# Seeding the fused diagonal maximum, masking the scores on TensorE, and moving one subtraction to GpSimd

## The diff under test

Four things change, all in the middle stage.

1. For query tiles 4 to 7 the maximum over the first 512 keys is now taken before the one that ends at the diagonal, kept as float32 in `part`, and given to the fused instruction of the diagonal as its initial value. The separate minimum over both parts at the end of each pair of heads is gone.
2. GpSimd's `affine_select` on the eight diagonal blocks of each head is gone.
3. In its place each of the eight diagonal chunks of scores gets a second matmul into the same bank: the mask as weights, the identity as the moving operand of 128 columns.
4. The low half of the activations (`hT`) is subtracted on GpSimd, behind its first low half of the probabilities, and no longer on VectorE in slot 4.

```diff
-    MAXIMA = [(7, 1), (7, 0), (0, 0), (6, 1), (6, 0), (1, 0), (2, 0), (5, 0), (5, 1), (3, 0), (4, 0), (4, 1)]
+    MAXIMA = [(7, 0), (7, 1), (0, 0), (6, 0), (6, 1), (1, 0), (2, 0), (5, 0), (5, 1), (3, 0), (4, 0), (4, 1)]
...
                     last = pe.matmul(bank[:, 0:e - c], kT[0:STACK + 1, u, t * P:(t + 1) * P],
-                                     qT[0:STACK + 1, u, q, c:e], start=True, stop=True)
+                                     qT[0:STACK + 1, u, q, c:e], start=True, stop=c != t * P)
+                    if c == t * P:
+                        last = pe.matmul(bank[:, 0:P], maskb[:, BANK - P:BANK], ident[:, :], start=False, stop=True)
                     last.then_inc(sc_ready, 1)
...
+                least = part[:, e, t - BANK // P:t - BANK // P + 1] if t >= BANK // P else -MASKED
                 if width + c * BANK == (t + 1) * P:
-                    dve.tensor_tensor_reduce(found, found, maskb[:, BANK - width:BANK], -1.0, -MASKED, ALU.add, ALU.min,
+                    if c:
+                        dve.wait_ge(mx_taken, 2 * (NM * n + MAXIMA.index((t, 0))) + e + 1)
+                    dve.tensor_tensor_reduce(found, found, maskb[:, BANK - width:BANK], -1.0, least, ALU.add, ALU.min,
                                              shift[:, p, e, t:t + 1]).then_inc(mx_taken, 1)
                 else:
-                    dve.tensor_reduce(part[:, p, e, t - BANK // P:t - BANK // P + 1], found, AX_X, ALU.max, negate=True
-                                      ).then_inc(mx_taken, 1)
+                    dve.tensor_reduce(least, found, AX_X, ALU.max, negate=True).then_inc(mx_taken, 1)
             if k == NM - 1:
                 dve.wait_ge(mx_taken, 2 * NM * (n + 1))
-                dve.tensor_tensor(shift[:, p, :, BANK // P:ST], shift[:, p, :, BANK // P:ST], part[:, p, :, :],
-                                  ALU.min).then_inc(shift_done, 1)
-                dve.wait_ge(shift_done, n + 1)
...
-                dve.tensor_tensor(hT[0:wt, q, 1, :], h[0:wt, q, :], hT[0:wt, q, 0, :], ALU.subtract
-                                   ).then_inc(hlo_done, 1)
...
-                    if i == 4:
-                        hidden(*at(m, r, -1, R))
...
-                for t in tiles:
-                    first = [k for k, c in enumerate(SC) if c[0] == t][0]
-                    pool.wait_ge(exp_done, NC * head(m, r) + first + 1)
-                    block = probs[:, r % 2, START[t] + t * P:START[t] + (t + 1) * P]
-                    pool.affine_select(out=block, in_=block, pattern=[[1, P]], compare_op=ALU.is_ge, fill=0.0, base=0,
-                                       channel_multiplier=-1).then_inc(causal, 1)
-                pool.wait_ge(causal, 2 * (len(LOW) * head(m, r) + n + 1))
...
+                pool.tensor_tensor(hT[0:wt, q, 1, :], h[0:wt, q, :], hT[0:wt, q, 0, :], ALU.subtract
+                                   ).then_inc(hlo_done, 1)
...
                 low(m, r, 0)
                 lows(*at(m, r, -1, R), 7)
+                hidden(*at(m, r, -1, R))
...
-        shifts = [sb("shift", [P, 2, 2, ST], F16), sb("part", [P, 2, 2, ST - BANK // P], F16),
+        shifts = [sb("shift", [P, 2, 2, ST], F16), sb("part", [P, 2, ST - BANK // P], F32),
```

More of the change, by code:

```diff
@@ L767, with attend_and_expand @@
 ALL_ROUNDS = round_number(FTILES - 1, "d", 1) + 1
-def attend_and_expand(nc, ctx, small, last_high, drained, q_d, k_d, v_d, o_d, maskb, qT, kT, qk_loaded, vn, v_loaded, probs, p_lo, o, o_stored,
+def attend_and_expand(nc, ctx, small, last_high, drained, q_d, k_d, v_d, o_d, ident, maskb, qT, kT, qk_loaded, vn, v_loaded, probs, p_lo, o, o_stored,
                       qw_gu, qw_d, lanes, rows, xT, ht_d, wd_d, wo, w_in, w_loaded, w,
@@ L821, in attend_and_expand @@
         mx_taken = sem("mx_taken")
-        shift_done = sem("shift_done")
         shift_turned = sem("shift_turned")
@@ L826, in attend_and_expand @@
         exp_done = sem("exp_done")
-        causal = sem("causal")
         lo_done = sem("lo_done")
@@ L1439, in lows, with hidden @@
                         pool_low(pool, kind, n, j, u, number)
+            def hidden(m, r):
+                if not unit(m, r):
+                    return
+                j, _, t = unit(m, r)
+                wt, e, q = tile_width(j), count(m, r), r % 2
+                pool.wait_ge(hhi_done, e + 1)
+                pool.tensor_tensor(hT[0:wt, q, 1, :], h[0:wt, q, :], hT[0:wt, q, 0, :], ALU.subtract
+                                   ).then_inc(hlo_done, 1)
             def step(m, r):
@@ L2255, in build @@
         ahead, second, units_done, units_stored, tiles_stored = attend_and_expand(
-                          nc, ctx, shifts, last_high, drained, q_d, k_d, v_d, o_d, maskb, qT, kT, qk_loaded, vn, v_loaded, probs, p_lo, o,
+                          nc, ctx, shifts, last_high, drained, q_d, k_d, v_d, o_d, ident, maskb, qT, kT, qk_loaded, vn, v_loaded, probs, p_lo, o,
                           o_stored, qw_gu, qw_d, lanes, rows, xT, ht_d, wd_d, wo, wo_in,
```

## What the kernel has to compute

```python
def attn(x, wq, wk, wv, wo):
    q, k, v = rope(x @ wq), rope(x @ wk), x @ wv      # 32 heads of q, 8 of k and v, 32 wide
    scores = einsum('bqhd,bkhd->bhqk', q, k) / sqrt(32)
    scores = scores + triu(-inf, k=1)                 # the causal mask
    return einsum('bhqk,bkhd->bqhd', softmax(scores), v) @ wo

def ffn(x, ...):
    w_gu = dequant(qweight_gu, ...)                   # 1024 x 5504, rebuilt from 4-bit words
    gate, up = split(x @ w_gu)
    return (silu(gate) * up) @ dequant(qweight_down, ...)

xn = layernorm(x)
out = x + attn(xn) * silu(ffn(xn))
```

## The kernel as it stood

| what | before |
|---|---|
| median of 3 runs (lowest, highest) | 2226.7 us (2225.89, 2227.05) |
| the profiled execution, its own time | 2221.89 us |
| its span in the profile | 2220.2 us |
| TensorE (PE) busy | 2134.3 us, 96% |
| VectorE (DVE) busy | 1531.8 us, 69% |
| ScalarE (ACT) busy | 949.9 us, 43% |
| GpSimd (POOL) busy | 1492.9 us, 67% |
| granted TensorE clock | 1.00 |

### Profiler output for the unedited kernel

One profiled execution on the slowest core, in us unless ns is written; L12 is line 12 of the kernel. 1 busy time (PEld: TensorE's weight loads), 2 busy tenths in 40 slices (PEclk: granted clock), 3 DMA queues, 4 the chain that ended last, 5 costly groups with the idle time before them and its releaser, 6 DMA issues.

```text
span 2220.2 us, 38322 instructions
## 1 busy us (share of the span) xinstructions
PE 2134.3 (96%) x14592; PEld 1072.4 (48%) x14592; DVE 1531.8 (69%) x2576; ACT 949.9 (43%) x1646; POOL 1492.9 (67%) x1355
## 2 busy tenths in 40 slices
PE   7999999999999999999999999999999999999998
PEld 4555544445444554445544454444444444444444
DVE  5655767777777777777776776369868865555564
ACT  4333146656555655556555566323322221111211
POOL 4857699999999899999999999767720013333332
PEclk9999999999999999999999999999999999999999
DMA  7345213544465435654356443667559874333332
GB/s 207 100 98 132 63 51 82 97 82 91 96 101 96 75 95 100 101 91 79 91 100 104 85 81 83 101 169 234 159 167 327 271 262 165 109 109 109 109 112 92
DMA packets 295768, 270.54 MB, mean 122 GB/s; under 512 B 196540, under 2 KB 252342, under 8 KB 292512
## 3 DMA queue, kind: packets, MB, share of 16 engines
q1 hardware_dynamic: 283680, 225.81, 41.5%
q0 software_dynamic: 11904, 42.28, 7.7%
HBM read 177.09 MB, written 91.13 MB: 121 GB/s over the span
## 4 chain that ended last, share of the span: by engine, by line
PE 63%; POOL 12%; DVE 8%; issue 6%; ACT 4%; DMA 3%; SPq 3%; ACTq 0%; DVEq 0%; POOLq 0%
PE gu_ps L1135 18%; PE out_ps L1778 9%; PE qk_ps L714 9%; PE out_ps L1758 7%; PE dn_ps L1767 5%; PE dn_ps L1778 4%; POOL room L1433 4%; PE sc_ps L1076 3%; POOL stock L139 3%; PE mx_ps L1053 3%; DVE hT L1363 2%; PE v_ps L697 2%; POOL room L1428 2%; PE o_ps L1098 2%; SPq L934 2%
## 5 line engine op out<-in xcount | busy, mean ns | idle before, releaser
L1135 PE MATMUL gu_ps<-xT,wg 128*128 128x512 f16 x4128 | 974.8, 378 | 4.3 <-DVE h L1354 4.3
L1433 POOL TENSOR_TENSOR room<-room 128x1152 f16<-128x1152 f32 x256 | 550.1, 2149 | 28.4 <-ACT room L1186 10.1
L1135 PEld LDWEIGHTS gu_ps<-xT,wg 128*128 128x128 f16 x4128 | 368.5, 97 | 384.0 <-DVE h L1354 6.1
L1186 ACT ACTIVATE room<-sc_ps 128x512 f32<-128x512 f32 (+3 forms) x768 | 349.1, 489 | 448.5 <-PE sc_ps L1076 447.8
L2125 POOL TENSOR_TENSOR xT<-arena,xT 128x1024 f16<-128x1024 f32 x40 | 85.2, 2130 | 415.9 <-ACT xT L1893 415.9
L1270 DVE CUSTOM_DVE_ANT_0 mx_ps<-mx_ps,maskb 128x384 f32<-128x384 f32 (+3 forms) x512 | 241.9, 513 | 154.6 <-PE mx_ps L1053 153.9
L1076 PE MATMUL sc_ps<-arena 97*128 97x512 f16 (+3 forms) x768 | 210.1, 327 | 27.2 <-DMA arena<-shT 19.5
L1053 PE MATMUL mx_ps<-arena 96*128 96x512 f16 (+3 forms) x768 | 194.4, 326 | 35.1 <-DVE part L1273 17.8
L1428 POOL TENSOR_SCALAR_AFFINE_SELECT room<-room 128x128 f32<-128x128 f32 x512 | 195.9, 405 | 26.4 <-ACT room L1186 25.0
L139 POOL DMA_INDIRECT stock<-table_scratch,rows x176 | 186.0, 1057 | 40.0 <-issue 29.1
L714 PE MATMUL qk_ps<-xT,w 128*128 128x512 f16 x960 | 212.5, 379 | 0.0
(11 more groups left out here) (150 smaller groups left out, 3027.1 us busy)
## 6 DMA issues: line engine op xcount, KB each, us to landing
hidden_scratch<-hT SPq DMA_DIRECT2D x84, 256.0 KB, 3.1
o_scratch<-room SPq DMA_DIRECT2D x64, 260.0 KB
room<-o_scratch SPq DMA_DIRECT2D x16, 1040.0 KB, 6.9
hT_in<-hidden_scratch SPq DMA_DIRECT2D x11, 1344.0 KB, 7.5
arena<-q_scratch SPq DMA_DIRECT2D x48, 256.0 KB, 5.6
stock<-in_qw_d SPq DMA_DIRECT2D x42, 256.0 KB
down_scratch<-wd SPq DMA_DIRECT2D x42, 256.0 KB, 3.4
xin<-in_x SPq DMA_DIRECT2D x16, 512.0 KB, 4.3
```

The lines of the kernel that those rows point to most:

```text
L1135: last = pe.matmul(to[:, :], wg[:, u, wp, s, cols], xT[:, xp, s, tokens], start=(s == 0 and k == 0), stop=(s == KT - 1 and k == 2))
L1186: act.activation(probs[:, r % 2, START[t] + c:START[t] + e], sc_ps[n % SC_BANKS][:, 0:e - c], ACT.Exp, scale=float(1.0 / np.sqrt(HD))).the ...
L1433: pool.tensor_tensor(p_lo[:, r % 2, c], probs[:, r % 2, c], p_hi[:, r % 2, c], ALU.subtract).then_inc(lo_done, 1)
```

## Timing with the edit

Change in run time: +2.6%.

The changed kernel takes 2282.96 us (median of 4 runs, 2280.34 to 2287.88) against 2226.3 us for the kernel before (4 runs, 2223.66 to 2227.05): a ratio of 1.0259, 95% interval 1.0246 to 1.0272. It is 57 us slower. The forecast was 2214 us, 2202 to 2234.

The account below looks back on a forecast made before the run. The prediction took TensorE as nearly full, its queue without gaps between waits on VectorE and the shift's DMA. It summed +28 - 17 - 22 - 2 = -13 us to 2214 us, 8 times in 10 between 2202 and 2234.

Parts of the forecast that it names:

- TensorE is close to full, and what is left are waits on VectorE and the shift's DMA: Where the change acts, TensorE is nearly full; the rest is waits on VectorE and the shift's DMA, 54 us, 300 to 1600 us.
- The mask matmuls add 28 us: On TensorE, 512 added mask matmuls of 128 columns, near 55 ns each, add near 28 us, all on the path.
- The minimum's removal gives 17 us: Between the last maximum and the shift's DMA, removing the 1.35 us minimum takes 17 us off TensorE's waits.
- With both engines lighter, 22 us of the waits for maxima go: With VectorE about 2.3 us and GpSimd 1.9 us lighter per step, some 22 of 34.8 us of maxima waits go.
- the 24 us for lighter engines: Lighter VectorE and GpSimd: some 22 us of waits for maxima, plus 2 us in the steps without attention.
- The 2 us more in the steps without attention: In the steps without attention, lighter VectorE and GpSimd were to save 2 us more.
- The other side: VectorE's instruction order, not load, makes it late; maxima waits stay, at most 17 us return against 28: 2238 us; slower: 0.20.

## Looking back

### Why the prediction was wrong

**The main cause.** Moving the low half of the activations from VectorE to GpSimd costs 68 us: with that one subtraction put back on VectorE and all else of the change kept, the kernel took 2215.0 us against 2283.0 us, and 2223.7 us for the kernel before. VectorE's zero point subtraction and nibble shift, both on operands in SBUF, stay open while GpSimd subtracts. The move adds 1.2 us to GpSimd's unbroken run and takes 1 us of work from VectorE, which then comes earlier to these instructions. Both parts cost time in the steps with attention: a subtraction of the same shape added on GpSimd, its result unused, 38 us, and leaving the subtraction out on both engines 28 us; the two together 55 us. That the second part works through VectorE's earlier arrival is the likely reading and not shown, as leaving the subtraction out also let a store and ScalarE go earlier. In one of the long stops the zero point subtraction stayed open for 4.1 us, the maximum behind it freed its PSUM bank late, and TensorE stopped for 3.2 us. Of the 68 us, 35 are idle time of TensorE, and 30 are the longer busy time of the same matmuls in the stretch where the clock falls: the granted clock fell to 1.2 GHz 15 times, 75 us in all, where the kernel before and the one with the subtraction back on VectorE show none.

The Trainium skill, "SBUF — State Buffer", section "Who interferes with whom", has the rule: VectorE and GpSimd share one pair of SBUF ports under an exclusive lock, and a VectorE instruction with two SBUF inputs contends with a GpSimd instruction that reads SBUF. The trace agrees: the held zero point subtraction has two SBUF inputs, GpSimd's subtractions read SBUF, and VectorE's instruction ended 0.56 us after GpSimd's run did. The Trainium skill, "TensorE: Matmul & The Clock Gate", section "What's actually happening", has TensorE's clock at 1.2 GHz when it is idle and at 2.4 GHz when it is busy; in the trace TensorE was mostly idle ahead of two such falls (busy for 1.02 us and 0.89 us of 3) and its clock stood at 1.2 GHz behind them, which agrees.

**TensorE is close to full, and what is left are waits on VectorE and the shift's DMA.** Right. TensorE was idle for 62 of the 1116 us with attention, and 54 us were such waits. With the mask matmuls added alone, 29 us of TensorE work more made the kernel 12 us slower, and part of the rest went into such waits.

**The mask matmuls add 28 us.** Right as TensorE time: 29 us measured, 57 ns each (a quarter of the 236 ns of a 512-column matmul is 59 ns, where the sum took 55). As kernel time the sum counted all of it, and it was 12.4 us (2236.05 against 2223.67). They are not what lowers the clock: added alone they left it at 1.00 but for 3.4 us, and the changed kernel without them was slower still, 2298.6 us. Why it was slower stays open; what the trace shows is that TensorE's waits for maxima grew from 51 to 87 us there and the time at half clock from 75 to 96 us.

**The minimum's removal gives 17 us.** Right in direction and near in size: seeding the diagonal maximum, the only difference between two of the kernels, took 2237.3 us to 2215.0 us, 22 us. In the changed kernel the waits for the shift's DMA, 19.5 us before, were gone. With the move undone they stood at 14.2 us though, so in that kernel the gain shows elsewhere: waits for maxima 14.1 us, against 26.2 us in the kernel without the seed.

**With both engines lighter, 22 us of the waits for maxima go.** This step failed, and alone it turned the sign: with the move undone the kernel is 9 us faster than before, near the 13 us that were forecast for the whole change. That nearness is partly luck: the mask matmuls cost 12 us and not 28, the seed gave 22 us and not 17, and the 24 us for lighter engines did not come. The sum held no cost for GpSimd's longer run and none for a lower clock. It took the 1605 ns of VectorE's subtraction and the 3.2 us of selects as load whose removal makes the engines punctual. The selects' removal gave nothing: with the mask on TensorE the kernel took 2236.05 us with them and 2237.32 us without. The subtraction's removal from VectorE made the kernel 33 us slower even when nobody did it (2247.6 against 2215.0 us). The waits for maxima rose from 34.8 to 51.4 us, and VectorE's busy time rose by 51 us, though it had less to do: its instructions stood open while GpSimd worked. A hint stood in the trace of the kernel before: VectorE's subtraction for the activations had a mean of 1605 ns and a shortest of 677 ns, and a minimum over eight columns a mean of 1347 ns and a shortest of 164 ns. Times so far above the shortest hold waiting.

**The 2 us more in the steps without attention.** Wrong: there the move costs 14 us, 11 of them idle time of TensorE. No variant separates the causes in these steps.

**The other side.** The strongest way to a slower end was named as VectorE's order rather than its load keeping the waits, at 2238 us. That is the right half of the mechanism; what it lacked is that instructions could get longer and that TensorE's clock could fall.

### What to carry to other kernels

A busy time of VectorE or GpSimd on SBUF operands can hold waiting time for the other engine. Where a group's mean is well above its shortest (VectorE's shift of the nibbles before: 933 ns against 279 ns), don't price the removal or the move of such work by its mean: look in the timeline at what GpSimd runs beside it, and at how long its unbroken run will be after the change. And when TensorE's stops get longer, look at the granted clock in windows of a few microseconds, since here nearly as much time was lost to the clock behind the stops as to the stops themselves (30 and 35 us).

### What the runs showed of the hardware

- An instruction of VectorE stayed open across two or three instructions of GpSimd that followed each other closely: the nibble shift at 433.99 us of the changed kernel took 4.76 us and ended 0.16 us behind the last of three subtractions. It did not get in between them.

```profile
433.31 4.17 POOL L1414 TENSOR_TENSOR room<-room 128x1152 f16<-128x1152 f32 x2
...
433.99 4.76 DVE L1291 TENSOR_SCALAR stock<-stock 128x256 uint32<-128x256 uint32 x1
...
437.44 1.15 POOL L1397 TENSOR_TENSOR wd<-wf,wd 128x512 f16<-128x512 f32 x1
```

- Work left out brought nothing or worse three times: the mask matmuls left out of the changed kernel (+16 us), the activations' subtraction left out on both engines (+33 us against the kernel with it on VectorE), and GpSimd's selects left out with the mask on TensorE (no gain, with VectorE's nibble shift from 798 to 1910 ns).
- Each of the 15 falls of the clock in the changed kernel, and each of the 25 in four of its variants, came right behind 3 us in which TensorE was busy for 0 to 1.2 us, and the half clock then lasted 3.4 or 6.8 us. The longest stop alone does not tell: with the activations' subtraction left out on both engines it was 2.1 us among the steps with attention and the clock fell 14 times there, with that subtraction back on VectorE it was 2.3 us and the clock never fell.
